# Last stage: transposed probabilities from a second score product, with the row maximum folded into it

## The edit

The original score tile is still computed, but only for its row minimum (of the negated, masked scores). VectorE splits this minimum of each query into two fp32r parts; a small product with the identity turns them into two rows of 512 queries, and ScalarE copies these rows into partitions 96 and 97 of the stack, beside rows of ones on the key side. A second product, with keys as the stationary side, then gives the scores of 128 keys by 512 queries with the row maximum already taken off; ScalarE takes the exponential straight from PSUM, with the mask as its bias for each partition, into the layout that the product with v needs. Each mix step takes two tiles and multiplies both with v and with a matrix of ones, so numerators and denominators add up in the same bank; the bank alternates between 6 and 7, and the ring of turned tiles has two banks in place of three. Every fourth head both are folded, and VectorE inverts the 128x512 denominators. The copies of transposed tiles, the transposes and the reload of wv for each batch are gone; the stack has four slots in place of three, each held until the turned products of its head are done.

```diff
-        fold = sb("l3_fold", [P, PD])
+        fold = sb("l3_fold", [P, 2, PD])
+        ones = sb("l3_ones", [P, PD])
+        identr = sb("l3_identr", [P, P], F32R)
         parts = sb("l3_parts", [P, 2, 2, L], F32R)
         mb = sb("l3_mb", [P, NK])
-        SR = 3
+        SR = 4
         stack = sb("l3_stack", [P, SR, L + NK], F32R)
         nz = sb("l3_nz", [P, 2, NK])
         xnext = nz[:, :, :].rearrange("p a (m c) -> p (a m) c", c=C)
-        pr = sb("l3_p", [P, 2 * LT, NK])
-        pT = sb("l3_pT", [P, 3, L])
-        turned_tile = [pT[:, i, :] for i in range(3)] + [wv[:, i, :] for i in range(CT)]
-        TURNED = len(turned_tile)
+        pT = sb("l3_p", [P, MT, L])
         nmax = sb("l3_nmax", [P, LT * PH])
-        den = sb("l3_den", [P, LT * PH])
-        rden = sb("l3_rden", [P, LT * PH])
-        rdx = sb("l3_rdx", [P, LT, P])
+        top = sb("l3_top", [P, 2, LT, 2], F32R)
+        mbT = sb("l3_mbT", [P, KT])
+        miT = sb("l3_miT", [P, LT], I32)
...
-        TURN0 = KT + 1
+        NM = PH * KT // 2
+        TURN0 = KT + 4
+
+        def row_step(h):
+            return h * KT + KT + 2
 
         def mix_step(m):
 
-            return TURN0 + 4 * m + 3 + LAG3
+            return TURN0 + 2 * m + 1 + LAG3
 
         def fold_step(c):
-            return mix_step(8 * c + 7) + 2
-
-        mix_at = {mix_step(m): m for m in range(2 * PH)}
+            return mix_step(16 * c + 15) + 2
+
+        row_at = {row_step(h): h for h in range(PH)}
+        mix_at = {mix_step(m): m for m in range(NM)}
         fold_at = {fold_step(c): c for c in range(CT)}
         STEPS = fold_step(CT - 1) + 1
...
-            return bank[4 + (b * TAKES + place[what]) % 3]
+            return bank[4 + (b * TAKES + place[what]) % 2]
...
             sp_.dma_start(bv[:, :], t["l3_bv"].partition_broadcast(P)).then_inc(sem["first_loaded"], 16)
-            sp_.dma_start(wv[:, :, :], t["l3_wv"]).then_inc(sem["wv_loaded"], 16)
+            sp_.dma_start(wv[:, :, :], t["l3_wv"]).then_inc(sem["first_loaded"], 16)
             act_.dma_start(mi[:, :], t["keymask"][0].partition_broadcast(P)).then_inc(sem["keymask_loaded"], 16)
+            act_.dma_start(miT[:, :], t["keymaskT"][0]).then_inc(sem["keymask_loaded"], 16)
...
+            dve_.memset(ones[:, :], 1.0).then_inc(sem["consts_ready"], 1)
+            dve_.tensor_copy(identr[:, :], ident[:, :]).then_inc(sem["consts_ready"], 1)
+            for i in range(2):
+                dve_.tensor_reduce(fold[:, i, :], ident[:, i * 2 * PD:(i + 1) * 2 * PD].rearrange("p (q d) -> p d q", d=PD),
+                                   axis=AX.X, op=ALU.add).then_inc(sem["consts_ready"], 1)
+            dve_.tensor_scalar(stack[3 * PD:3 * PD + 2, :, L:L + NK], ident[0:2, 0:1].unsqueeze(1).broadcast_to([2, SR, NK]), 0.0, 1.0,
+                               ALU.mult, ALU.add).then_inc(sem["consts_ready"], 1)
...
-            if b + 1 < B:
-                sp_.wait_ge(sem["mix_mm"], (b + 1) * 2 * PH)
-                sp_.dma_start(wv[:, :, :], t["l3_wv"]).then_inc(sem["wv_loaded"], 16)
...
-                pe_.wait_ge(sem["first_loaded"], 4 * 16)
+                pe_.wait_ge(sem["first_loaded"], 5 * 16)
+                pe_.wait_ge(sem["consts_ready"], 7)
...
-                if at >= 3:
-                    signal, n = emptied_by(at - 3)
+                if at >= 2:
+                    signal, n = emptied_by(at - 2)
                     pe_.wait_ge(sem[signal], n)
                 return ring_bank(b, what)
-
-            def turn(h, s):
-                ps = t_bank(("turn", h * KT + s))
...
             def scores(h, lt):
                 n, H = b * NS + h * LT + lt, b * PH + h
...
                                     stack[0:3 * PD, si, L + half * L:L + (half + 1) * L], start=True, stop=True)
                 mm.then_inc(sem["scores_mm"], 1)
 
+            def row(h):
+                H = b * PH + h
+                ps = t_bank(("row", h))
+                pe_.wait_ge(sem["top_ready"], 2 * H + 2)
+                for lt in range(LT):
+                    mm = pe_.matmul(ps[0:2, lt * P:(lt + 1) * P], top[:, H % 2, lt, :], identr[:, :], start=True, stop=True)
+                mm.then_inc(sem["row_mm"], 1)
+
+            def turned(h, s):
+                H = b * PH + h
+                si = H % SR
+                ps = t_bank(("turned", h * KT + s))
+                if s == 0:
+                    pe_.wait_ge(sem["row_ready"], H + 1)
+                pe_.matmul(ps, stack[0:3 * PD + 2, si, L + s * P:L + (s + 1) * P], stack[0:3 * PD + 2, si, 0:L],
+                           start=True, stop=True).then_inc(sem["turned_mm"], 1)
+
             def mix(m):
-                h, half = divmod(m, 2)
-                if half == 0 and b * PH + h:
-                    pe_.wait_ge(sem["part_taken"], b * PH + h)
-                last = b * NT + h * KT + 4 * half + 3
-                for signal in ("pT_act", "pT_dve"):
-                    pe_.wait_ge(sem[signal], last // 2 + 1)
+                h, pair = divmod(m, 4)
+                H = b * PH + h
+                if pair == 0 and H >= 2:
+                    pe_.wait_ge(sem["part_taken"], H - 1)
+                last = b * NT + h * KT + 2 * pair + 1
+                pe_.wait_ge(sem["p_ready"], last + 1)
                 for q in range(4):
-                    k = b * NT + h * KT + 4 * half + q
-                    mm = pe_.matmul(bank[7][32 * q:32 * q + 32, :], vt[:, 4 * half + q, h * PD:(h + 1) * PD],
-                                    turned_tile[k % TURNED], start=half == 0, stop=half == 1)
+                    s = 2 * pair + q % 2
+                    mm = pe_.matmul(bank[6 + H % 2][32 * q:32 * q + 32, :], vt[:, s, h * PD:(h + 1) * PD] if q < 2 else ones[:, :],
+                                    pT[:, (b * NT + h * KT + s) % MT, :], start=pair == 0, stop=pair == 3)
                 mm.then_inc(sem["mix_mm"], 1)
 
             def fold_heads(c):
-                ps = t_bank(("norm", c))
...
+                for i, what in ((1, "den"), (0, "num")):
+                    ps = t_bank((what, c))
+                    pe_.wait_ge(sem["part_taken"], b * PH + 4 * c + 4)
+                    for r in range(4):
+                        mm = pe_.matmul(ps[32 * r:32 * r + 32, :], fold[:, i, :], part[:, r, :], start=True, stop=True)
+                    mm.then_inc(sem[f"{what}_mm"], 1)
 
             for step in range(STEPS):
                 if 0 <= step - TURN0 < NT:
-                    turn(*divmod(step - TURN0, KT))
+                    turned(*divmod(step - TURN0, KT))
+                if step in row_at:
+                    row(row_at[step])
                 if step < NT and step % 2 == 0:
                     scores(step // KT, step % KT // 2)
                 if step in mix_at:
...
-            def turned(k):
...
+            dve_.wait_ge(sem["mb_ready"], 2 * (b + 1))
 
             def masked(n):
-                dve_.wait_ge(sem["scores_mm"], b * NS + n + 1)
-                if b * NS + n >= 2:
-                    dve_.wait_ge(sem["p_ready"], b * NS + n - 1)
+                N = b * NS + n
+                dve_.wait_ge(sem["scores_mm"], N + 1)
+                if N >= 2:
+                    dve_.wait_ge(sem["z_ready"], N - 1)
                 dve_.tensor_tensor_reduce(
                     out=nz[:, n % 2, :], in0=psum[:, (n % 2) * 2 * BANK:(n % 2 + 1) * 2 * BANK], in1=mb[:, :], scale=-1.0,
                     scalar=3.0e38, op0=ALU.add, op1=ALU.min, accum_out=nmax[:, n:n + 1]).then_inc(sem["z_ready"], 1)
 
+            def split_top(h):
+                H = b * PH + h
+                least = nmax[:, h * LT:(h + 1) * LT]
+                dve_.wait_ge(sem["z_ready"], b * NS + (h + 1) * LT)
+                if H >= 2:
+                    dve_.wait_ge(sem["row_mm"], H - 1)
+                dve_.tensor_copy(top[:, H % 2, :, 0], least).then_inc(sem["top_ready"], 1)
+                dve_.wait_ge(sem["top_ready"], 2 * H + 1)
+                dve_.tensor_tensor(top[:, H % 2, :, 1], least, top[:, H % 2, :, 0].bitcast(F32),
+                                   ALU.subtract).then_inc(sem["top_ready"], 1)
+
             def take_part(h):
-                dve_.wait_ge(sem["mix_mm"], (b * PH + h) * 2 + 2)
+                H = b * PH + h
+                dve_.wait_ge(sem["mix_mm"], 4 * H + 4)
                 if h == 0:
                     dve_.wait_ge(sem["low_ready"], (b + 1) * NP)
                 if h >= 4:
-                    dve_.wait_ge(sem["fold_mm"], b * CT + h // 4)
-                dve_.tensor_copy(part[:, h % 4, :], bank[7]).then_inc(sem["part_taken"], 1)
+                    dve_.wait_ge(sem["num_mm"], b * CT + h // 4)
+                    dve_.wait_ge(sem["den_mm"], b * CT + h // 4)
+                dve_.tensor_copy(part[:, h % 4, :], bank[6 + H % 2]).then_inc(sem["part_taken"], 1)
 
             def normalised(c):
-                dve_.wait_ge(sem["rdT_done"], b * CT + c + 1)
-                dve_.wait_ge(sem["fold_mm"], b * CT + c + 1)
```

(148 more changed lines are left out.)

## The program it belongs to

```python
def _L3_xattn_ref(x, latents, attention_mask, ...):
    # B = 4, 512 queries, 512 + 512 keys, 16 heads of 32
    q, k, v = ...                         # projections of latents and of x | latents
    scores = q @ k.T / 32                 # a row for each query: 1024 keys
    scores = where(key is kept, scores, -inf)   # int mask over the 512 context tokens
    attn = softmax(scores, axis=-1)
    out = (attn @ v) @ out_w + out_b + latents
    ...                                   # rmsnorm, MLP with GELU, residual
```

## Where the time went without the edit

| what | value |
| --- | --- |
| time, median of 3 | 4563.69 us (4563.56 to 4566.95) |
| profiled execution, time | 4561.62 us |
| profiled execution, span | 4559.8 us |
| busy: PE, PEld, DVE, ACT, POOL | 3818.1, 1833.4, 2979.0, 1462.1, 1633.6 us |
| mean granted TensorE clock | 0.910 |
| transposes of probabilities (L1637) | 2048, 317.7 us busy |
| their copies, ACT and DVE (L1849, L1761), window 3300 to 4560 | 194 and 195, 0.579 and 0.691 us each |
| masked minima (L1779), DVE | 256, 310.2 us busy |
| wide exponentials (L1859), ACT | 256, 294.4 us busy |

### Its profile

How to read it: one execution, slowest core, us unless ns; L and a number is a source line. 1 busy time by engine, 2 the same in 40 slices (tenths; PEclk the granted TensorE clock), 3 DMA queues, 4 the chain that set the end, 5 groups by cost and what they waited for, 6 DMA issues and landing times. The chain is left out here.

```text
span 4559.8 us, 45695 instructions
## 1 busy us (share of the span) xinstructions
PE 3818.1 (84%) x15488; PEld 1833.4 (40%) x15488; DVE 2979.0 (65%) x4588; ACT 1462.1 (32%) x3020; POOL 1633.6 (36%) x1455
## 2 busy tenths in 40 slices
PE   6988989578887969878796985769999999989988
PEld 3544545233333423333333332324544544544543
DVE  4776868368997878888787889714812821840660
ACT  5675858111111211111121111103711720641550
POOL 1011010257756656575655655613202202201310
PEclk9999999788888979888897986779999999999999
DMA  5042240211011110101111010123113213212311
GB/s 138 10 90 41 59 80 1 75 37 37 19 37 56 56 64 28 49 35 42 50 46 56 28 60 15 46 114 118 46 64 109 61 46 120 58 57 76 85 45 37
DMA packets 89640, 261.61 MB, mean 57 GB/s; under 512 B 14272, under 2 KB 37696, under 8 KB 72512
## 3 DMA queue, kind: packets, MB, share of 16 engines
q1 hardware_dynamic: 68960, 211.72, 14.6%
q0 software_dynamic: 18432, 37.77, 3.5%
q10 hardware_dynamic: 2016, 9.19, 0.5%
HBM read 208.83 MB, written 49.81 MB: 57 GB/s over the span
## 5 line engine op out<-in xcount | busy, mean ns | idle before, releaser
L1374 POOL TENSOR_TENSOR rw_S<-rw_S,rw_recept 128x512 f32<-128x512 f32 x512 | 728.9, 1431 | 601.0 <-DVE rw_S L1107 545.2
L1107 DVE TENSOR_TENSOR_SCAN rw_S<-rw_decay,rw_s,rw_kv 128x512 f32<-128x512 f32 x512 | 819.3, 1618 | 9.0
L1031 PE MATMUL psum<-rw_xf,rw_w 128*128 128x512 f32 x1280 | 598.2, 617 | 11.0 <-DVE rw_xf L1217 6.4
L482 ACT ACTIVATE l_p<-l_nz,l_nmax 128x512 f32<-128x512 f32 x512 | 365.5, 716 | 63.7 <-DVE l_nmax L425 62.4
L1859 ACT ACTIVATE l_p<-l_nz,l_nmax 128x1024 f32<-128x1024 f32 x256 | 294.4, 1150 | 262.6 <-DVE l_nmax L1779 252.8
L1031 PEld LDWEIGHTS psum<-rw_xf,rw_w 128*128 128x128 f32 x1280 | 245.2, 197 | 322.8 <-issue 309.4
L303 PE MATMUL psum<-ident,l_p 128*128 128x128 f32 x2048 | 324.5, 283 | 47.5 <-ACT l_pT L471 43.8
L1637 PE MATMUL psum<-ident,l_p 128*128 128x128 f32 x2048 | 317.7, 287 | 40.7 <-ACT l_wv L1849 16.2
L425 DVE CUSTOM_DVE_ANT_0 l_nz<-psum,l_mask 128x512 f32<-128x512 f32 x512 | 331.1, 683 | 12.5 <-PE psum L313 8.7
L1101 DVE TENSOR_TENSOR rw_kv<-psum,rw_key 128x1024 f32<-128x1024 f32 x256 | 312.2, 1220 | 29.9 <-PE psum L955 20.3
L955 PE MATMUL psum<-rw_value_parts,rw_pick 32*128 32x512 f32 x1024 | 212.0, 497 | 139.1 <-DVE rw_kv L1101 136.5
(11 more groups left out here) (205 smaller groups left out, 6191.5 us busy)
## 6 DMA issues: line engine op xcount, KB each, us to landing
rw_w<-in_rw_w SPq DMA_DIRECT2D x64, 1024.0 KB, 4.8
l_stack<-k_parts POOLq DMA_DIRECT2D x192, 128.0 KB, 2.6
k_parts<-l_parts SPq DMA_DIRECT2D x32, 512.0 KB, 2.7
l_part<-in_l_m SPq DMA_DIRECT2D x32, 512.0 KB, 3.4
l_qs<-q_parts SPq DMA_DIRECT2D x96, 128.0 KB, 4.4
l_stack<-q_parts POOLq DMA_DIRECT2D x192, 64.0 KB, 2.3
rw_xf<-x_scratch SPq DMA_DIRECT2D x8, 1024.0 KB, 6.9
rw_x<-x_scratch SPq DMA_DIRECT2D x8, 1024.0 KB, 4.8
```

The costliest lines, as they stand in the source:

```text
L482: act_.activation(pr[:, N % (3 * LT), :], nz[:, N % 3, :], ACT.Exp, scale=-1.0, bias=nmax[:, n:n + 1], accum_out=den[:, n:n + 1]).then_inc ...
L1031: mm = pe_.matmul(ps, weight[:, k, m * P:(m + 1) * P], x[:, k, :], start=k == 0, stop=k == CT - 1)
L1107: dve_.tensor_tensor_scan(S[:, T % SLOTS, 1:L + 1], side["decay"][:, g, :], kvb[:, T % 2, :], s0[:, item % B, g, j:j + 1], ALU.mult, ALU.a ...
L1374: pool_.tensor_tensor(S[:, T % SLOTS, 0:L], S[:, T % SLOTS, 0:L], sides[item % 2]["recept"][:, g, :], ALU.mult).then_inc(sem["rS_ready"], 1)
```

## Forecast, written ahead of the run

VectorE and TensorE were taken to share the limit in the attention part before, three balanced engines after. Saving 133 us, less 40 for the reciprocal and 12 for batch ends, left 81 us: 4470 us, between 4405 and 4525.

## Measured

New time over old: 1.0192, so slower.

| | before | changed |
| --- | --- | --- |
| time, median of 4 | 4563.88 us (4563.56 to 4566.95) | 4652.98 us (4649.70 to 4653.57) |
| profiled span | 4559.8 us | 4651.2 us |
| mean granted TensorE clock | 0.910 | 0.904 |
| busy PE, DVE, ACT | 3818.1, 2979.0, 1462.1 us | 3904.3, 2898.1, 1399.4 us |

The ratio is 1.0192 (95% interval 1.0175 to 1.0210): 89 us slower. VectorE and ScalarE became less busy, TensorE more.

The account below looks back on a forecast made before the run.

Parts of the forecast that it names:

- the saving of 2.1 us that was forecast: Steady head of the attention part: 8.68 us before, taken as 6.6 us after; over 64 heads 133 us saved.
- The size of a mixing product: TensorE, each head: eight mixing products cover 1.06 us, so the doubled mixing was priced at 2 x 1.06 us.
- Which engine ends up full: Steady head: ScalarE about 6.1 us, VectorE about 5.9, TensorE 6.4; three balanced engines with bubbles, so 6.6 us.
- tile products: Score products on TensorE, each head: 16 at about 0.24 us each when streaming.
- the row step: Small added step in each head that handles the row: about 0.4 us of TensorE.
- VectorE before: Steady head before the change: VectorE fills about 8.0 us of 8.68 with four masked minima and five copies.
- The inversion: 512-wide reciprocal on VectorE: estimated 3.3 us, 16 times, 53 us in all, 40 us of it on the path.
- The strongest rival that the forecast named: Two banks serialise product and exponential: 9.5 us a head, about 4668 us; chance of ending slower 0.04.
- Start and drain: Batch ends: later first tile, longer last drain, first projections waiting for a weight load; about 3 us a batch, 12 us.

## Looking back

### Why the prediction was wrong

**Main cause.** The change was forecast to save 81 us (range 39 to 159 us) and cost 89 us. Two of its parts that stand on the path made the loss, and both concern the denominators: products with ones, which doubled the steps of mixing (1.62 us a head), and the inversion of 128x512 sums at each fold, which holds both banks that TensorE needs (2.6 us a fold, and more where the granted clock fell behind it). Without the products with ones the changed kernel took 4567.8 us, 85 us less; with a copy in place of the 128x512 inversion it took 4588.9 us, 64 us less; with both it took 4495.7 us, 157 us less and 66 us below the kernel before (4561.9 us beside it). So the denominators eat more than the rest of the change saves. How much the rest would save with denominators got more cheaply is not shown by that 66 us, because the last of these kernels computes none at all, which the kernel before does. Against the kernel before, the loss lies where heads are folded and at the ends of the batches; in the steady heads, those without a fold (9.10 us, before 8.68), what is missing is the saving of 2.1 us that was forecast.

**The size of a mixing product (the step that failed first).** The forecast took eight mixing instructions in 1.06 us for eight products, and priced the 16 products of the new head at 2.12 us. An f32 product is two instructions here: 2048 instructions stand for 1024 products. The eight instructions are one step of four products side by side in four column groups, 1.00 us each time, and the new head has four steps and not two: 4.0 us. The two column groups that ones fill are not free, because they push the products with v into twice as many steps. Without them the steady head went from 9.10 to 7.48 us. The Trainium skill (TensorE: Matmul & The Clock Gate, "The mechanism" in the part on packing small matmuls) says that products in distinct tiles of the array overlap. The trace agrees: four products of 32 columns take 1.00 us, and one of 128 columns, in the MLP, takes 0.88 us (two instructions; 512 of them fill 225.6 us). What counts here is the number of steps, not of products.

**Which engine ends up full.** The forecast had VectorE at 5.9, ScalarE at 6.1 and TensorE at 6.4 us a head, and 6.6 us for the head. VectorE (5.95) and ScalarE (6.09) came out as said. TensorE took the whole of a 9.10 us head: 1.9 us more for mixing, tile products at 0.34 us each and not 0.24 (0.7 us with the score products at 0.235), 0.57 us for the row step and not 0.4. In these times about 0.3 us is waiting for a bank: a third bank in the ring shortened the head by 0.28 us. With TensorE's share wrong, the 6.6 us that the forecast took for the head, and with it the 2.1 us saved in each of 64, fell away. (For VectorE before, the forecast's rows add up to 8.3 us and not to its 8.0; they overlap a little, and 7.95 us was measured.)

**The inversion: size right, the clock left out.** Its length was estimated at 3.3 us from the shorter ones and measured 3.358 us. Of 53 us in all, 40 us were put on the path. The copy in its place saved 64 us, though a copy still takes 0.69 us, so all of the inversion stood on the path and something came on top. The trace parts the two. The denominators hold one of the two ring banks and the numerators the other, so TensorE stops until the inversion ends. Twelve of the folds stand between heads and four end a batch. In the five of the twelve where the granted clock stayed at 1.00 the head took 13.6 us, against 11.0 us with the copy: 2.6 us, what the inversion is longer than the copy (2.67 us). At the end of a batch, from the last score product to the output product, it is again 2.6 us (20.0 us, with the copy 17.4). Over 16 folds that is 42 us. At the seven others between heads the granted clock was 0.50 (the lower level, 1.2 GHz) for 3 to 10 us, beginning at the end of TensorE's 2.6 us of standing still or within a microsecond behind it, and the heads took up to 17.7 us: 15 us more in all. The 32 instructions of each output product, which start right behind an inversion, took 15.1 us at a granted clock of 0.89, and 13.4 us at 1.00 with the copy: 7 us. So the lower clock made about 22 of the 64 us, and the forecast had no term for it. Cut into four pieces behind the next row minima, with both banks emptied first by copies, the same inversion cost the folds between heads nothing beyond the copy, the clock did not fall there, and the kernel took 4607.5 us.

**The strongest rival that the forecast named** was that two banks make product and exponential take turns, 9.5 us a head and 4668 us. The time came near it (4653 us), but not for that reason: with a third bank the head still took 8.82 us, and the kernel 4617.4 us, 36 us less.

**Start and drain.** A later first tile, a longer drain and a wait of the first projections for one more weight load were forecast at 3 us a batch together, 12 us. The wait was 3.1 us once, in the first batch. From the last score to the output product a batch takes 20.0 us and took 14.2. Of these 5.8 us, 3.4 us are the inversion, which the forecast counted apart; the other 2.4 us are near what was forecast.

**Left open.** The two edits gave less than 2 x 1.0 us a head for the ones; the trace shows TensorE waiting for the copy of the row then, but a kernel without that wait was not tried. Why the granted clock fell at seven folds between heads and not at five with the same wait stays open. So does the division of the 2.6 us at a fold between the banks that the inversion holds and the late row minimum, and whether emptying the banks or cutting the inversion up cured it.

### What to carry to other kernels

Before pricing products from a timeline, divide its instruction count by the products that the code issues. When small products share the array, count steps: a second use of column groups is free only if the groups were spare. A wide, slow operation on an engine with time to spare can first empty the shared banks and then run in pieces between the operations that others wait for; here that gave back 45 us. An engine's slack in the mean says nothing of one piece of 3.4 us in one place. Where equal stretches of a trace differ in length, put their granted clocks side by side: here that alone parted 13.6 from 17.7 us.

### What the runs showed of the hardware

- VectorE's inversion of 128x512 f32 from PSUM takes 3.358 us, where a copy of that shape takes 0.69 us; 128x128 in SBUF takes 0.95 us. The Trainium skill (VectorE: DVE Perf Modes, "Walkthrough: the 8-slice pipeline in each mode") says that this operation is an iterated divide with a repeat count of 8. No run here shows the repeats; what the trace shows is 4.9 times the time of a copy.
- The granted clock can fall to 0.50 around a short wait of TensorE, but need not: with a wait of 2.62 us each time it fell at seven of twelve folds, where a mixing instruction then took 1.07 us in place of 0.62, and stayed at 1.00 at five. At the end of all four batches, behind a wait of 3.41 us, the output product took 15.1 us in place of 13.4.
- A TensorE that shows 9.08 us busy of 9.10 can still be waiting 0.28 us a head: its rows are longer than their spacing (a score pair shown at 0.63 us is followed by the next product 0.47 us after its start), and the overlap covers the wait.
